# A selective scan in units of 4 states x 32 channels, with replicas of delta and u that serve four units

## The diff under test

A unit becomes 4 states x 32 channels. A direction's 16 units are 4 blocks of channels times 4 sets of states; the first eight units take blocks 0 and 1 in turn through the four sets, the last eight blocks 2 and 3. A replica of delta and one of u (each a block, spread by DMA from DRAM) stay in SBUF for four units; C's replicas (each a set, by DMA) for a whole direction. B's replica is made by TensorE into PSUM once for two units, out of a high and a low part of B and C that ScalarE and TensorE split; for GpSimd's units it comes by DMA into SBUF. u is no longer split into a high and a low part; the step `low_u` on VectorE, `high_u` on ScalarE and `stack_u` are gone. VectorE's product reads u's replica from SBUF and B's from PSUM. The background order and the units of several single steps are set anew. The core of the diff:

```diff
+    SL = 4
+    CH = P // SL
+    SETS = S // SL
+    BLOCKS = D // CH
+    GROUPS = SETS * BLOCKS
+    PAIR = 2 * SETS
...
+    def place(s):
+        k = s % GROUPS
+        return s // GROUPS, k % PAIR // 2, 2 * (k // PAIR) + k % 2
+    def last_use(g):
+        return PAIR * (g // 2) + PAIR - 2 + g % 2
...
-        (1, (17,), "turn", 0, 0), (1, (18,), "turn", 0, 1), (1, (18,), "delta", 0, 0), (1, (19,), "delta", 0, 1),
-        (0, (20, 20, 20, 20), "net1", 0, 1), (0, (21, 21, 21, 21), "net1", 1, 1), (0, (21, 21, 22, 22), "net1", 2, 1),
-        (0, (22, 22, 22, 22), "net1", 3, 1), (1, (23,), "log", 0, 0), (1, (23,), "log", 0, 1),
-        (0, (24, 24, 25, 25), "net2", 0, 1), (1, (27,), "B", 0, 0),
-        (1, (27,), "B", 0, 1), (1, (28,), "C", 0, 0), (1, (28,), "C", 0, 1), (1, (28, 29), "net0", 0, 0),
...
+        (1, (17,), "turn", 0, 0), (1, (17,), "turn", 0, 1), (1, (18,), "delta", 0, 0), (1, (19,), "delta", 0, 1),
+        (0, (20, 20, 20, 20), "net1", 0, 1), (0, (21, 21, 21, 21), "net1", 1, 1), (1, (21, 22), "BC", 0, 0),
+        (1, (22, 23), "BC", 0, 1), (1, (23,), "log", 0, 0), (1, (23,), "log", 0, 1),
+        (0, (24, 24, 24, 24), "net1", 2, 1), (0, (25, 25, 25, 25), "net1", 3, 1), (0, (26, 26, 27, 27), "net2", 0, 1),
...
-        u_1=9, statistics=9, high_u_1=10, low_u_1=11, aggregate=10, rough_rstd=11,
-        inverse=12, normalise=(15, 16), exp_0=20, small_0=21, constants=21,
-        log1p_0=23, softplus_0=24, u_0=26, high_u_0=28, low_u_0=28, silu=26,
-        exp_1=U + 4, small_1=U + 5,
-        softplus_1=U + 7, skip_term=U + 6, gate_y=U + 3)
+        statistics=9, u_1=10, aggregate=10, rough_rstd=11, inverse=11, normalise=(13, 16),
+        exp_0=20, small_0=21, constants=21, store_bc_0=24, log1p_0=23, softplus_0=24, u_0=27, silu=28,
+        gate_y=U + 3, exp_1=U + 4, small_1=U + 5, skip_term=U + 6, softplus_1=U + 8, store_bc_1=U + 8)
...
+            def spread_block(rep, rows, d, g, loaded):
+                sp.dma_start(rep[:, g, :], rows[d, g * CH:(g + 1) * CH, :].unsqueeze(1).to_broadcast([CH, SL, L]))\
+                    .then_inc(loaded[g], 16)
+            def spread_set(rep, slot, d, row, loaded):
+                sp.dma_start(rep[:, slot, :], bc_rows[d, row:row + SL, :].unsqueeze(0).to_broadcast([CH, SL, L]))\
+                    .then_inc(loaded[slot], 16)
+            def load_first_u(b, d):
+                after(sp, u_stored, 16 * (2 * b + d + 1))
+                for g in range(2):
+                    spread_block(u_rep, u_rows, d, g, u_rep_loaded)
+            def load_second_block(phase, d, g):
+                after(sp, a_ready[HALVES - 1], GROUPS * (phase - 1) + last_use(g) + 1)
+                spread_block(d_rep, delta_rows, d, g, d_rep_loaded)
+            def load_sets(phase, d, t):
+                after(sp, ch_ready, GROUPS * (phase - 1) + GROUPS - PAIR + 2 * t + 2)
+                spread_set(C_rep, t, d, S + t * SL, C_rep_loaded)
+                if t % 2 == 0:
+                    spread_set(B_sb, t // 2, d, (t + 1) * SL, B_sb_loaded)
...
@@ gpsimd
             def input_term(b, s):
-                after(pool, u_sb_loaded[s // SHARE % NU], 16 * (UNITS // SHARE // NU * b + s // SHARE // NU + 1))
...
-                pool.tensor_tensor(h[:, s % NH, :], u_sb[:, s // SHARE % NU, :], B_rep[s // GROUPS][:], ALU.mult)\
+                pool.tensor_tensor(h[:, s % NH, :], u_rep[:, g, :], B_sb[:, t // 2, :], ALU.mult)\
                     .then_inc(bx_gpsimd_ready, 1)
...
@@ scalar
+                elif step == "BC":
+                    rows = slice(4 * S * arg + 2 * S, 4 * S * (arg + 1))
+                    act.copy(bc_parts[rows, cols(half)], src[rows, :]).then_inc(bc_ready, 1)
...
+            def high_bc(b, arg, half, bank):
+                after(act, bc_full, HALVES * (2 * b + arg) + half + 1)
+                after(act, B_rep_ready, UNITS // 2 * b + GROUPS // 2 * (arg - 1))
+                rows = slice(4 * S * arg, 4 * S * arg + 2 * S)
+                act.copy(bc_parts[rows, cols(half)], work[bank][rows, :])
+                after(act, bc_stored, 16 * (2 * b + arg - 1))
+                rows = slice(2 * S * arg, 2 * S * (arg + 1))
+                act.copy(bc[rows, cols(half)], work[bank][rows, :])\
+                    .then_inc(bc_high_ready, 1)
...
@@ vector
             def input_term(b, s):
-                n = UNITS * b + s
-                after(dve, u_rep_ready, by_vector(b, s) + 1)
-                if s % GROUPS == 0:
-                    after(dve, B_ready, HALVES * (2 * b + s // GROUPS + 1))
-                after(dve, ch_ready, n - NH + 1)
-                dve.tensor_tensor(h[:, s % NH, :], u_rep[:], B_rep[s // GROUPS][:], ALU.mult).then_inc(bx_ready, 1)
+                d, t, g = place(s)
+                if t == 0:
+                    after(dve, u_rep_loaded[g], 16 * (2 * b + d + 1))
+                if s % 2 == 0:
+                    after(dve, B_rep_ready, UNITS // 2 * b + s // 2 + 1)
+                after(dve, ch_ready, UNITS * b + s - NH + 1)
+                dve.tensor_tensor(h[:, s % NH, :], u_rep[:, g, :], B_rep[:], ALU.mult).then_inc(bx_ready, 1)
...
@@ tensor
+            def replicate_B(b, s):
+                d, t, g = place(s)
+                rows = slice(4 * S * d, 4 * S * (d + 1))
+                if s % GROUPS == 0:
+                    after(pe, bc_ready, HALVES * (2 * b + d + 1))
+                after(pe, bx_ready, by_vector(b, s))
                 for half in range(HALVES):
-                    last = pe.matmul(u_rep[:, cols(half)], sel, stack[d][:, t, cols(half)],
+                    last = pe.matmul(B_rep[:, cols(half)], select[rows, t, :], bc_parts[rows, cols(half)],
                                      start=True, stop=True)
-                last.then_inc(u_rep_ready, 1)
+                last.then_inc(B_rep_ready, 1)
```

More of the change, by code:

```diff
@@ L52, in build_scan_and_gate @@
     assert D == P and F == BANK and HALVES == 2 and GROUPS == 16
-    assert NB > 2 and UNITS % NCG == 0 and UNITS % NH == 0 and QUADS == SHARE
-    def group(k):
-        return PER_Q * (k % QUADS) + k // QUADS
+    assert NB > 2 and UNITS % NCG == 0 and UNITS % NH == 0 and QUADS == SHARE == BLOCKS == SETS
+    def place(s):
[3 more added lines that the diff above has]
+        return PAIR * (g // 2) + PAIR - 2 + g % 2
     def on_gpsimd(s):
@@ L88, in build_scan_and_gate @@
-        (1, (U + 6,), "log", 1, 0), (1, (U + 6,), "log", 1, 1), (0, (U + 7,), "store", 0, 0),
-        (0, (U + 7,), "store", 0, 1), (1, (U + 8,), "C", 1, 0), (1, (U + 8,), "C", 1, 1)]
+        (0, (U + 5,), "store", 0, 0), (0, (U + 5,), "store", 0, 1), (1, (U + 5, U + 6), "BC", 1, 0),
+        (1, (U + 6, U + 7), "BC", 1, 1), (1, (U + 7,), "log", 1, 0), (1, (U + 7,), "log", 1, 1),
+        (1, (U + 8, U + 8, U + 8, U + 8), "net1", 1, 0)]
     AT = dict(
-        u_1=9, statistics=9, high_u_1=10, low_u_1=11, aggregate=10, rough_rstd=11,
@@ L93, in build_scan_and_gate @@
-        inverse=12, normalise=(15, 16), exp_0=20, small_0=21, constants=21,
-        log1p_0=23, softplus_0=24, u_0=26, high_u_0=28, low_u_0=28, silu=26,
-        exp_1=U + 4, small_1=U + 5,
-        softplus_1=U + 7, skip_term=U + 6, gate_y=U + 3)
-    start = [(1, tuple(min(u, UNITS - 2) for u in units) if step == "net0" else units, step, arg, half)
-             for ahead, units, step, arg, half in body if ahead == 1]
+        statistics=9, u_1=10, aggregate=10, rough_rstd=11, inverse=11, normalise=(13, 16),
@@ L100, in build_scan_and_gate @@
+        exp_0=20, small_0=21, constants=21, store_bc_0=24, log1p_0=23, softplus_0=24, u_0=27, silu=28,
+        gate_y=U + 3, exp_1=U + 4, small_1=U + 5, skip_term=U + 6, softplus_1=U + 8, store_bc_1=U + 8)
+    start = [(1, {"net0": tuple(min(u, UNITS - 2) for u in units), "BC": (25, 25) if units[0] < U else units}
+              .get(step, units), step, arg, half) for ahead, units, step, arg, half in body if ahead == 1]
+    start.sort(key=lambda part: part[1][0])
     end = [step for step in body if step[0] == 0]
@@ L154, in build_scan_and_gate @@
         delta_rows = nc.dram_tensor("delta_rows", [2, D, L], F32).ap()
-        d_rep = sb("d_rep", [P, ND, L])
         pos = sb("pos", [D, L])
[L157 to L164, removed]
+        u_rows = nc.dram_tensor("u_rows", [2, D, L], F32).ap()
+        bc = sb("bc", [P, L])
+        bc_rows = nc.dram_tensor("bc_rows", [2, 2 * S, L], F32).ap()
+        bc_parts = sb("bc_parts", [P, L], F32R)
+        d_rep = sb("d_rep", [P, BLOCKS, L])
+        u_rep = sb("u_rep", [P, BLOCKS, L])
+        B_sb = sb("B_sb", [P, SETS // 2, L])
+        C_rep = sb("C_rep", [P, SETS, L])
         h = sb("h", [P, NH, L])
@@ L172, in build_scan_and_gate @@
         dt_sb = first[:, 4 * D:4 * D + 2 * R].rearrange("p (d r) -> p d r", d=2)
-        a_nat = first[0:GROUPS, 5 * D:7 * D].rearrange("g (d p) -> g d p", d=2)
         second = h[:, NH - 2, :]
-        a_sc = second[0:GROUPS, 0:2 * P].rearrange("g (d p) -> g d p", d=2)
```

(165 more changed lines are left out.)

120 lines of the change are left out of this document (46 added, 74 removed).

## The computation

```python
xn = layernorm(x)
def selective_scan(x, x_proj_w, dt_proj_w, dt_proj_b, A_log, Dp):   # 16 states
    A = -exp(A_log)
    delta, Bm, Cm = split(x @ x_proj_w.T, [32, 48])                 # rank 32, then 16 and 16
    delta = softplus(delta @ dt_proj_w.T + dt_proj_b)
    deltaA = exp(delta[..., None] * A)
    BX = delta[..., None] * Bm[:, :, None, :] * x[..., None]
    hs[t] = deltaA[t] * hs[t-1] + BX[t]                              # along the 1024 steps
    return einsum('blds,bls->bld', hs, Cm) + Dp * x
s = selective_scan(xn, forward weights) + flip(selective_scan(flip(xn), backward weights))
g = silu(net of three layers with weights +1 and -1, 256-512-512-128, on [xn, -xn])
out = x + s * g
```

## Baseline

| what | value |
|---|---|
| measured time, median of 3 runs | 1060.7 us (1060.67 to 1066.37) |
| profiled execution: its own time, its span | 1058.5 us, 1056.7 us |
| granted TensorE clock, mean | 0.845 of full speed |
| busy: VectorE, GpSimd, TensorE, ScalarE | 935.0, 850.4, 768.9, 679.0 us |
| data moved by DMA, mean rate | 208.40 MB, 197 GB/s |

### One profiled run, no edit

How to read it: one execution, slowest core, us unless ns; L and a number is a source line. 1 busy time by engine, 2 the same in 40 slices (tenths; PEclk the granted TensorE clock), 3 DMA queues, 4 the chain that set the end, 5 groups by cost and what they waited for, 6 DMA issues and landing times.

```text
span 1056.7 us, 11945 instructions
## 1 busy us (share of the span) xinstructions
PE 768.9 (73%) x2698; PEld 356.5 (34%) x2698; DVE 935.0 (88%) x942; ACT 679.0 (64%) x1077; POOL 850.4 (80%) x400
## 2 busy tenths in 40 slices
PE   3667777858686886768777786786877858687765
PEld 1233433424233342333324242342433424233331
DVE  4499899898999899898988989979899898999984
ACT  3566866576764776658766577646767476764652
POOL 2198897888987898868988789786897788988985
PEclk9888887978979698888889888888888978979886
DMA  2798969798797988879889886978969897798971
GB/s 62 173 223 212 223 176 230 196 220 203 183 236 189 221 194 198 203 200 236 204 187 215 209 211 167 236 186 205 211 175 229 197 214 183 182 233 211 232 186 40
DMA packets 82225, 208.40 MB, mean 197 GB/s; under 512 B 9088, under 2 KB 34592, under 8 KB 82208
## 3 DMA queue, kind: packets, MB, share of 16 engines
q1 hardware_dynamic: 82208, 208.22, 82.2%
HBM read 176.74 MB, written 14.68 MB: 181 GB/s over the span
## 4 chain that ended last, share of the span: by engine, by line
issue 43%; POOL 27%; PE 9%; DMA 7%; ACT 5%; DVE 4%; SPq 4%; POOLq 1%; DVEq 0%; ACTq 0%
POOL ch L476 17%; DMA u_sb<-u_rows 6%; POOL h L466 5%; PE work L904 3%; POOL small L451 3%; DVE h L787 2%; SPq L323 2%; PE work L925 2%; ACT decay L526 2%; POOL delta L458 2%; DMA d_rep<-delta_rows 1%; ACT L571 1%; SPq L357 1%; PE work L908 1%; POOLq L24 1%
## 5 line engine op out<-in xcount | busy, mean ns | idle before, releaser
L476 POOL TENSOR_TENSOR ch<-h,C_rep 128x1024 f32<-128x1024 f32 x256 | 613.8, 2405 | 152.4 <-DVE h L787 150.9
L787 DVE TENSOR_TENSOR_SCAN h<-decay,h 128x512 f32<-128x512 f32 x512 | 612.5, 1236 | 36.0 <-ACT decay L526 32.1
L526 ACT ACTIVATE decay<-d_rep,neg_A 128x512 f32<-128x512 f32 x512 | 347.6, 689 | 233.6 <-DVE h L787 193.7
L872 PE MATMUL u_rep<-u_stack,spread 128*128 128x512 f32 x384 | 175.9, 544 | 148.8 <-DVE h L765 130.9
L765 DVE TENSOR_TENSOR h<-u_rep,B_rep 128x1024 f32<-128x1024 f32 x192 | 231.4, 1205 | 33.6 <-PE u_rep L872 30.5
L466 POOL TENSOR_TENSOR h<-u_sb,B_rep 128x1024 f32<-128x1024 f32 x64 | 159.3, 2490 | 35.3 <-DMA u_sb<-u_rows 35.3
L872 PEld LDWEIGHTS u_rep<-u_stack,spread 128*128 128x128 f32 x384 | 72.5, 217 | 268.6 <-DVE h L765 213.8
L882 PE MATMUL y<-ch,gather 128*32 128x512 f32 x1024 | 145.6, 694 | 7.4 <-POOL ch L476 7.4
L918 PE MATMUL work<-h_hi,w 128*128 128x512 f32 x256 | 112.4, 439 | 1.7 <-ACT pos L543 1.7
L918 PE MATMUL work<-h_lo,w 128*128 128x512 f32 x256 | 105.0, 410 | 0.0
L925 PE MATMUL work<-h,w 128*128 128x512 f32 x128 | 71.8, 689 | 21.4 <-DVE small L745 21.4
(11 more groups left out here) (93 smaller groups left out, 681.0 us busy)
## 6 DMA issues: line engine op xcount, KB each, us to landing
d_rep<-delta_rows SPq DMA_DIRECT2D x256, 512.0 KB, 6.2
u_sb<-u_rows SPq DMA_DIRECT2D x64, 512.0 KB, 6.9
delta_rows<-delta SPq DMA_DIRECT2D x16, 512.0 KB, 3.6
u_stack<-u_hi SPq DMA_DIRECT2D x32, 256.0 KB, 6.0
u_stack<-u_lo SPq DMA_DIRECT2D x32, 256.0 KB, 4.4
x_in<-in_x SPq DMA_DIRECT2D x8, 512.0 KB, 5.2
x_res<-in_x SPq DMA_DIRECT2D x8, 512.0 KB, 5.6
out<-x_res SPq DMA_DIRECT2D x16, 256.0 KB, 2.3
```

The source lines that it names most:

```text
L476: pool.tensor_tensor(ch[:, s % NCG, :], h[:, s % NH, :], C_rep[s // GROUPS][:], ALU.mult)\
L526: act.activation(decay[:, k, :], d_rep[:, s % ND, steps(s, k)[1]], ACT.Exp, scale=neg_A[:, s // GROUPS, g:g + 1])\
L787: dve.tensor_tensor_scan(into, a, into, initial, ALU.mult, ALU.add).then_inc(scanned[k], 1)
L872: last = pe.matmul(u_rep[:, cols(half)], sel, stack[d][:, t, cols(half)], start=True, stop=True)
```

## On the chip

Change in run time: +0.92%.

The changed kernel takes 1071.3 us (median of 7 runs, 1070.4 to 1072.9) against 1061.7 us (7 runs): ratio 1.0092, 95% interval 1.0068 to 1.0116. It is slower by about 1%, where 1009 us and a clear gain had been forecast.

The account below looks back on a forecast made before the run. VectorE, busy 88% of the span, was taken to bound the kernel where the change acts. The terms 1060.7 - 42.9 - 15 - 10 + 16 gave about 1009 us, with 980 to 1038 us in 8 of 10 cases.

Parts of the forecast that it names:

- the wait for TensorE's replica: VectorE's input products waiting for TensorE's replica, 30.5 us in 24 waits; half counted as saved, 15 us.
- VectorE's own work: In VectorE's queue, u's low part goes: 16 subtractions, 30.1 us, plus 12.8 us waiting for ScalarE's high part, together 42.9 us.
- ScalarE was said to have slack: On ScalarE, 64 copies of B and C and 16 high parts become 96 copies; claimed to fit, no time added.
- the scans' waits for decays: VectorE's scans wait 32.1 us for decays, ScalarE 38.0 us for delta's replicas by DMA; 10 us counted as saved.
- The allowance: New waits at the 16 changes of direction, for u through DRAM and GpSimd's later softplus: 1 us each, 16 us added.
- the strongest rival: Delta's and u's replicas 6.2 us late at each direction change: 16 stalls, 99 us, 1092 us; slower by over 1%: 0.07.

## Review

### Why the prediction was wrong

**The main cause: the sum over the states lost half of its overlap.** The change was to remove work from VectorE, and it did, but the new order of units puts only two blocks of channels into each quad, the four units that are summed together. The sum's 1024 matmuls write strips of 32 rows of y, and matmuls of a quad that write different strips run side by side: four at a time before, two now. Their busy time went from 145.6 to 272.1 us. With nothing changed but the strips (four in turn, so that the states are summed into other channels), the changed kernel took 1015.4 us, 0.9616 of the kernel before, where the change as made has 1.0092: 0.9616 / 1.0092 = 0.953, some 50 us (56 us as the plain difference to 1071.3). That is most of the 62 us by which the kernel missed the forecast of 1009. The kernel before, given two strips, took 1083.2 us beside 1056.6. A slower clock is not the reason: the granted TensorE clock was 0.845 of full speed in the profile before and 0.877 after.

The Trainium skill, "TensorE: Matmul & The Clock Gate", Part 3 on packing small matmuls, says that outputs at different strips of 32 PSUM partitions run concurrently, and that matmuls start and end in the order of the program. This case agrees: halving the strips multiplied the busy time by 272.1 / 145.6 = 1.87, and what stood behind the longer sum came later.

It is the length of the sum in the queue that counts, not its place ahead of the replica alone. With the two-strip sum moved one unit later, behind the replica, every run took longer, 1092.4 us at the least. In the profile steps of the net then stood behind the sum, ScalarE waited for them, and the decays behind those came late to the scans: 114.0 us of such waits instead of 23.8.

**The step that failed: what TensorE does was counted as replicas only.** The forecast compared VectorE with GpSimd and ScalarE, and gave the sum no term, though TensorE was busy 73% of the span. It halved the wait for TensorE's replica, 30.5 us, to 15 us, because one replica serves two units. Fewer and shorter replicas were right (175.9 to 106.6 us busy), but the wait is set by what stands ahead of the replica in the queue, and the sum there grew by 126.5 us. The wait came out at 71.6 us: 19.6 in the opening and 52.0 behind it, where the kernel before had 24.0. With four strips these 52.0 us are 3.9, so one replica for two units does save waits once the sum is nearly as short as it was (163.3 us). VectorE's wait at its step of softplus had no term in the forecast either: it went from 13.4 us, of which 12.4 were for GpSimd, to 22.9 us for ScalarE's logarithm, and is 8.3 us with four strips.

**The step that held: VectorE's own work.** The low part of u and the wait for the high part, 42.9 us, are gone. The product of delta and x gave 4.4 us of it back (34.1 to 38.5 us busy).

**A smaller step that failed: ScalarE was said to have slack.** The forecast took 10 us off the scans' waits for decays, because ScalarE would wait less for delta's replicas, and put ScalarE's new copies of B and C at nothing. ScalarE's 38.0 us of waits for those replicas are gone, but in the trace before only some 5 of the scans' 32.1 us stood right behind one of them. The scans' waits fell to 23.8 us, by 8.3, and that this is near 10 is luck: 14.7 of the 23.8 us stand right behind the copies of B and C, for which ScalarE waits on TensorE, and with four strips the waits for decays are 39.5 us, 30.0 of them behind these copies. What the kernel would gain with the copies elsewhere was not run.

**The opening was left out.** VectorE's first product starts at 51.5 us instead of 42.5. The first replica of B, and on ScalarE the first decays, stand behind B's and C's two-step split and four steps of the net. With the first replica issued ahead of those steps, and nothing else changed, the product came earlier but not the scan, and the time stayed at 1071.1 us; moving the net's steps on both engines brought the first scan forward by 8.1 us, of which 3.2 us were left in the span. So the opening is a late start, and no run here repaired it.

**The allowance and the strongest rival did not come.** 16 us were allowed for changes of direction, and late replicas of delta and u were to cost up to 99 us in the other direction. VectorE waited for no DMA of a replica. The transfers' share of the DMA engines halved, 82.2% to 41.4%; the only waits seen to go with it are those of ScalarE for delta's replicas, which had held VectorE for some 5 us.

Put together, on VectorE: -42.9 for u's low part, +4.4 for the product with x, +2.7 for more copies of A in the opening (1.0 to 3.7 us), +41.1 for the replica, +9.5 at the step of softplus, -8.3 for decays, +2.0 before the last gate, +2.2 for the products' other waits: +10.7 us, against 13.3 us of span (1056.7 to 1070.0). The remaining 2.6 us were not followed.

With four strips the kernel comes near the forecast, 1015.4 us against 1009, but only the 42.9 us went as counted. The waits for the replica fell by 7.0 us instead of 15 (23.5 are left, 19.6 of them in the opening), those for decays rose by 7.4 us where 10 were to go, and the 16 us for changes of direction were not needed. That the errors nearly cancel is luck.

What stays open: in the run with four strips the sum is short but adds states into the wrong channels; an order of units that has four blocks in each quad and sums rightly was not run, and what it would cost in replicas kept in SBUF is unknown.

### What to carry to other kernels

When the work is tiled anew, list for each engine what the old order gave for free, here four neighbouring matmuls in four strips. A group whose count and size stay the same is not thereby unchanged: compare its busy time with count times mean (145.6 us against 1024 x 694 ns = 711 us shows that it overlaps). And a wait for an engine is forecast from everything that stands ahead of the awaited step in its queue, not from the step's own time.

### What the runs showed of the hardware that was not expected

VectorE's product of delta and x, both in SBUF, took 1.22 us in the opening, before GpSimd has its first unit, and 2406 ns in the mean of the run; the input product of the same size, with one operand in PSUM, took 1202 ns in the mean. That fits two engines competing for SBUF, but no run here took GpSimd's work away to test it. The Trainium skill, "GPSIMD Engine Reference", section 1 on specifications, says that GpSimd shares its SBUF interfaces with VectorE, with contention for instructions that have two SBUF inputs; the two durations agree with it.
